# A two-layer perceiver on one core: first cross-attention on 64 rows, head copies without GpSimd, and the spread of a maximum issued ahead of small products

**Profile.** The page is one execution under the profiler, slowest core; times in us unless marked ns, Lnnn a source line. Parts: engine busy times, 40 slices in busy tenths (PEclk is TensorE's granted clock), DMA queues, the critical chain, the costliest instruction groups (busy, mean ns, idle before and its releaser), DMA issues.

```text
span 356.3 us, 7810 instructions
## 1 busy us (share of the span) xinstructions
PE 280.6 (79%) x3060; PEld 170.3 (48%) x3061; DVE 236.2 (66%) x576; ACT 172.4 (48%) x311; POOL 56.0 (16%) x181
## 2 busy tenths in 40 slices
PE   0019494979997998699999996767999999858954
PEld 0003331536363777554445553254656666544742
DVE  4988599977879968449633445576567776265634
ACT  3769597765547555340100000537687877802430
POOL 3203030800000120110002002122122222102002
PEclk9999768799999999899999998788699999975975
DMA  6990000000004999591000000000000000000001
GB/s 169 242 378 8 1 2 0 1 3 2 0 4 84 210 219 238 158 368 20 0 0 0 0 2 0 1 0 2 3 4 5 6 4 6 4 2 1 4 2 29
DMA packets 6320, 19.41 MB, mean 54 GB/s; under 512 B 1156, under 2 KB 2692, under 8 KB 5252
## 3 DMA queue, kind: packets, MB, share of 16 engines
q1 hardware_dynamic: 6277, 18.82, 19.5%
HBM read 12.07 MB, written 0.26 MB: 35 GB/s over the span
## 4 chain that ended last, share of the span: by engine, by line
PE 60%; DVE 26%; ACT 8%; issue 3%; POOL 1%; DMA 1%; DVEq 0%; ACTq 0%
PE PS L1099 56%; DVE sm L743 3%; DVE sm L691 3%; DVE big L798 2%; ACT big L426 2%; PE PS L1288 2%; DVE w L901 2%; DVE sm L900 1%; DVE yq L749 1%; DVE yq L989 1%; DVE yq L807 1%; POOL rstd L322 1%; ACT sa L426 1%; DMA x<-x_in 1%; ACT xT L535 1%
## 5 line engine op out<-in xcount | busy, mean ns | idle before, releaser
L1053 DVE TENSOR_REDUCE sm<-PS 128x1 f32<-128x512 f32 x64 | 42.8, 689 | 23.4 <-PE PS L1099 21.3
L426 ACT ACTIVATE big<-PS,cols,sm 128x512 f32<-128x512 f32 (+1 forms) x40 | 33.0, 866 | 3.3 <-PE PS L1099 2.8
L591 ACT ACTIVATE yq<-PS,sm 128x512 f32<-128x512 f32 x44 | 29.8, 687 | 9.8 <-PE PS L1099 9.1
L322 POOL TENSOR_TENSOR rstd<-veps,mhalf 128x1 f32<-128x1 f32 x24 | 12.6, 549 | 134.5 <-DVE veps L626 134.5
L1099 PE MATMUL PS<-sa,w 128*32 128x36 f32 (+1 forms) x320 | 30.8, 280 | 2.4 <-ACT w L558 2.4
L1099 PE MATMUL PS<-yq 128*128 128x384 f32 x96 | 31.1, 486 | 0.0
L1099 PE MATMUL PS<-big,yq 96*128 96x512 f16 x64 | 25.9, 411 | 5.3 <-DVE sm L1053 2.8
L1099 PE MATMUL PS<-yq,big 99*128 99x128 f16 x256 | 26.2, 226 | 4.8 <-issue 2.0
L535 ACT COPY xT<-PS 128x512 f32<-128x512 f32 x5 | 2.9, 588 | 51.6 <-PE PS L1288 51.6
L1099 PE MATMUL PS<-diag,ones 128*128 128x128 f32 x14 | 4.3, 398 | 28.8 <-DVE diag L671 19.7
L1099 PE MATMUL PS<-yq,tern 128*128 128x512 f16 (+1 forms) x48 | 22.4, 468 | 4.5 <-issue 2.2
(11 more groups left out here) (246 smaller groups left out, 570.6 us busy)
## 6 DMA issues: line engine op xcount, KB each, us to landing
big<-yq SPq DMA_DIRECT2D x24, 256.0 KB, 5.2
cx<-ctx_in SPq DMA_DIRECT2D x8, 384.0 KB, 11.2
w<-w_in SPq DMA_DIRECT2D x9, 256.0 KB, 4.3
yq<-w_in SPq DMA_DIRECT2D x1, 2304.0 KB, 10.5
wa<-wa_in SPq DMA_DIRECT2D x1, 1156.0 KB, 18.6
sa<-wx_in SPq DMA_DIRECT2D x1, 768.0 KB, 14.7
rows<-rows_in SPq DMA_DIRECT2D x1, 580.0 KB, 16.3
tern<-rows_in SPq DMA_DIRECT2D x1, 512.0 KB, 8.9
```

Of the source, the lines that this page charges most:

```text
L322: pool.tensor_tensor(rstd[:, t:t + 1], veps[:, t:t + 1], mhalf[:, t:t + 1], ALU.pow)\
L426: return nc.scalar.activation(o, i, func, bias=bias, scale=scale, **kw)
L591: nc.scalar.activation(pt(i), PS[:, ST_BANK[i % 2], :], ACT.Exp, scale=s1(M_ES))\
L1053: V.tensor_reduce(s1(M_MX + i % 8), PS[:, S_BANK[i % 3], :], AX, ALU.max, negate=True)\
```

**Timings so far.**

- runs: 360.36, 357.14, 362.20 us (median 360.36)
- profiled execution: 358.14 us, span 356.3 us, mean granted TensorE clock 0.91
- busy in the span: PE 280.6 us (79%), DVE 236.2 (66%), ACT 172.4 (48%), POOL 56.0 (16%)
- chain that ended last: PE 60%, DVE 26%, ACT 8%, issue 3%

**Reference program.**

```python
def bitnet_linear(x, W, b):
    w_scale = jnp.maximum(jnp.mean(jnp.abs(W)), 1e-05)
    qW = jnp.sign(W) * (jnp.abs(W) > 0.5 * w_scale).astype(W.dtype)
    i_scale = jnp.maximum(jnp.max(jnp.abs(x)), 1e-08) / 127.0   # over the whole tensor
    qx = jnp.clip(jnp.round(x / i_scale), -128.0, 127.0)
    return jnp.einsum('...i,oi->...o', qx, qW) * (w_scale * i_scale) + b
...
vis = bitnet_linear(dinov2_features, W_d2v, b_d2v)
image_embeds = bitnet_linear(vis, W_img, b_img)
fused = bitnet_linear(text_embeddings, W_txt, b_txt)
for Wa, ba in ((W_att0, b_att0), (W_att1, b_att1)):
    kv = bitnet_linear(image_embeds, Wa, ba)               # 64 columns
    k = jnp.concatenate([kv, kv], axis=-1)                 # the same 64 twice
    scores = jnp.einsum('bse,bpe->bsp', fused, k) * inv_sqrt_e
    attn = jax.nn.softmax(scores, axis=-1)
    fused = fused + 0.1 * jnp.einsum('bsp,bpe->bse', attn, k)
```

**Change tried.**

- In the third layer the second half of the context (chunks 8 to 15) is multiplied by the attention weights with the two heads' columns exchanged (`tern[:, 512:640]`, filled by `swap_heads` on DVE while it waits for the second layer's spread), with a scale and a bias exchanged in the same way (`M_WB`, `M_SCB`, `M_ATS`). So head j lies in rows 64j for tiles 0 and 1 and in the other 64 rows for tiles 2 and 3. The scores of tiles t and t + 2 are made as alternating products over 64 rows each, in two row halves of the array, and their tiles are handled in the order 0, 2, 1, 3. `mixed` multiplies 64 columns in place of 128, and the sum is read twice from PSUM. The zeros in `tmp` go.
- The head copies of POOL go: DVE writes three heads of kexp in the self-attentions; in the long attention ACT writes heads 2 and 3, between its query copies.
- The second layer's `spread_max` comes before the text, offset and bound products; the bound products go to the head of the third layer, ahead of its spread; the weight sums come first and use another bank.
- A tiny exponential after the GELUs; the flag loads of DVE and PE come before the queries.

```diff
+            def swap_heads():
+                dve.wait_ge(s["ternary"], 5)
+                dve.wait_ge(s["ld_cols"], 16)
+                V.tensor_copy(tern[:, 512:576], tern[:, 448:512])
+                V.tensor_copy(tern[:, 576:640], tern[:, 384:448])
+                V.tensor_copy(sm[0:64, M_ATS:M_ATS + 1], cols[64:128, K_ATT:K_ATT + 1])
+                V.tensor_copy(sm[64:128, M_ATS:M_ATS + 1], cols[0:64, K_ATT:K_ATT + 1])
...
                 if part == 0:
...
+                    V.tensor_copy(sm[0:64, M_WB:M_WB + 1], sm[0:64, M_WS + 4:M_WS + 5])
+                    V.tensor_copy(sm[64:128, M_WB:M_WB + 1], sm[64:128, M_WS + 3:M_WS + 4])
...
+                if layer == 2:
+                    V.tensor_tensor(s1(M_SCB), s1(M_WB), s1(M_SI + 2), ALU.mult)
...
             for j in range(2):
-                if j:
-                    V.memset(tmp[:, :, 0:64], 0.0)
-                else:
-                    V.memset(tmp[:, :, 64:128], 0.0)
-                V.tensor_tensor(tmp[:, :, 64 * j:64 * j + 64], fused[:, :, 0:64], fused[:, :, 64:128], ALU.add)\
-                    .then_inc(s["fk_tok"], 1)
+                for h in range(2):
+                    c = 64 * (j ^ h)
+                    V.tensor_tensor(tmp[:, 2 * h:2 * h + 2, c:c + 64], fused[:, 2 * h:2 * h + 2, 0:64],
+                                    fused[:, 2 * h:2 * h + 2, 64:128], ALU.add).then_inc(s["fk_tok"], 1)
...
-                for h in (0, 1):
+                for h in (0, 1, 3):
                     V.tensor_scalar(kexp[:, h, :], mix[:, :], hm[:, h:h + 1], None, ALU.mult).then_inc(s["k_evd"], 1)
...
+            nc.scalar.activation(s1(M_EXP0), s1(M_Z4), ACT.Exp)
             rows_to_features(3)
...
+            def last_heads(r):
                 act.wait_ge(s["lq_low"], r + 1)
-                affine(head_queries(r, 2), split_queries(r), scale=hm[0:96, 2:3]).then_inc(s["lq_e2"], 1)
+                for h in (2, 3):
+                    affine(head_queries(r, h), split_queries(r), scale=hm[0:96, h:h + 1]).then_inc(s["lq_e2"], 1)
+            long_queries(0)
+            long_queries(1)
+            last_heads(0)
+            long_queries(2)
+            last_heads(1)
+            long_queries(3)
+            last_heads(2)
+            last_heads(3)
...
+                    if layer == 2 and c >= NCH // 2:
+                        w = tern[:, 512:640]
...
-                for t in range(T):
+                for t in range(2):
                     if j:
-                        pe.wait_ge(s["kp_l"], t + 1)
+                        pe.wait_ge(s["kp_l"], t + 3)
                     for b in range(4):
-                        c = 128 * t + 32 * b
-                        last = mm(PS[32 * b:32 * b + 32, t, :], xT[:, c:c + 32], big[:, 0, chunk(4 * t + b)])
+                        for h in range(2):
+                            p0, c = 64 * (j ^ h), 128 * (t + 2 * h) + 32 * b
+                            last = mm(PS[32 * b:32 * b + 32, t + 2 * h, :], xT[p0:p0 + 64, c:c + 32],
+                                      big[p0:p0 + 64, 0, chunk(4 * (t + 2 * h) + b)])
                     last.then_inc(s["sc_ps"], 1)
...
-                            last = mm(PS[32 * b:32 * b + 32, MIX_BANK[t], 0:128],
-                                      wt[:, t, 128 * k + 32 * b:128 * k + 32 * b + 32],
-                                      big[:, 1, c:c + 64].unsqueeze(1).broadcast_to([128, 2, 64]),
+                            last = mm(PS[32 * b:32 * b + 32, MIX_BANK[n], 0:64],
+                                      wt[:, t, 128 * k + 32 * b:128 * k + 32 * b + 32], big[:, 1, c:c + 64],
                                       start=(k == 0), stop=(k == 3))
```

More of the change, by code:

```diff
@@ L444, in quantise, with ctx_evacuate @@
                            bias=sm[0:pn, M_MAG:M_MAG + 1]).then_inc(s["quant_act"], 1)
-            def ctx_evacuate(layer, bias, with_sum=False):
+            def ctx_evacuate(layer, bias, with_sum=False, swapped=None):
                 for c in range(NCH):
+                    scale = s1(M_SC + layer)
+                    if c >= NCH // 2 and swapped is not None:
+                        scale, bias = s1(M_SCB), swapped
                     act.wait_ge(s["ctx_mm"], NCH * layer + c + 1)
                     kw = {"accum_out": avg[:, c:c + 1]} if with_sum else {}
-                    affine(big[:, 0, chunk(c)], PS[:, c % 4, :], scale=s1(M_SC + layer), bias=bias, **kw)\
+                    affine(big[:, 0, chunk(c)], PS[:, c % 4, :], scale=scale, bias=bias, **kw)\
                         .then_inc(s["ctx_ev"], 1)
@@ L744, in _ @@
                     link(last)
-                last = global_scale(layer, 8 if layer == 0 else NCH, (M_WS, M_WS + 1, M_WA)[layer])
+                last = global_scale(layer, 8 if layer == 0 else NCH, (M_WS, M_WS + 1, M_WA)[layer],
+                                    swap_heads if layer == 1 else None)
+                if layer == 2:
+                    V.tensor_tensor(s1(M_SCB), s1(M_WB), s1(M_SI + 2), ALU.mult)
                 last.then_inc(s["scale_ready"], 1)
@@ L836, in _ @@
                 ternary_of((5 + j,))
[L837 to L840 removed]
+                for n, t in enumerate(PAIR_ORDER):
+                    dve.wait_ge(s["pv_ps"], T * j + n + 1)
+                    f = fused[:, t, :].rearrange("p (a n) -> p a n", a=2)
+                    V.scalar_tensor_tensor(f, PS[:, MIX_BANK[n], 0:64].unsqueeze(1).broadcast_to([128, 2, 64]),
+                                           s1(M_RD + t), f, ALU.mult, ALU.add).then_inc(s["pv_read"], 1)
                 dve.wait_ge(s["pv_read"], T * j + T)
@@ L982, in _ @@
             add_bias(R_BO)
+            link(V.memset(diag[:, 64:128], 0.0))
+            dve.wait_ge(s["flag_ok"], 1)
+            in_bounds = dve.value_load(flags[0:1, 0:1], min_val=0, max_val=1)
             for r in range(R):
@@ L1143, in _ @@
                     transpose_rows(6, qb, identb[:, :], 1).then_inc(s["txt_tp"], 1)
+                    pe.wait_ge(s["wabs"], 2)
+                    mm(PS[:, 7, 128:130], ones[:, :], s1(M_ABS + 5, 2)).then_inc(s["ws_ps"], 1)
+                elif layer == 2:
+                    pe.wait_ge(s["bound_in"], 1)
+                    pe.wait_ge(s["ctx_sums"], 1)
+                    mm(PS[:, 6, 0:128], ones[:, :], mix[:, 0:128])
+                    mm(PS[:, 6, 128:256], ones[:, :], mix[:, 128:256])
+                    mm(PS[:, 6, 256:256 + B], A("wv", DC + 1), csum[0:DC + 1, :]).then_inc(s["bound_ps"], 1)
+                spread_max()
                 if layer == 1:
@@ L1208, in transposed, with mixed @@
                     for k in range(4):
-                        last = nc.tensor.transpose(PS[:, 4 + t % 2, tile(k)], work[:, t, tile(k)], ident)
+                        last = nc.tensor.transpose(PS[:, 4 + n % 2, tile(k)], work[:, t, tile(k)], ident)
                     last.then_inc(s["sc_tp"], 1)
-                def mixed(t):
-                    if t % 2:
-                        pe.wait_ge(s["sc_teva"], 2 * j + t // 2 + 1)
+                def mixed(n):
+                    t = PAIR_ORDER[n]
+                    if n % 2:
+                        pe.wait_ge(s["sc_teva"], 2 * j + n // 2 + 1)
                     else:
-                        pe.wait_ge(s["sc_tev"], 2 * j + t // 2 + 1)
+                        pe.wait_ge(s["sc_tev"], 2 * j + n // 2 + 1)
                     for k in range(4):
```

85 lines of the change are left out of this document (31 added, 54 removed).

**Estimate beforehand.** The prediction took hand-overs between TensorE (60% of the chain) and VectorE (26%) as the bound; 2.65 - 0.4 + 2.6 + 0.2 + 2.3 + 0.4 = 7.75 us off 358.14 gave 350.4, stated as a 351.7 us median, range 346 to 356.

**Outcome.** The kernel now needs 2.5% less time.

The changed kernel takes **350.36 us** (median of 348.56, 350.63, 350.08 and 351.25; the kernel before beside it 359.6), a ratio of 0.975 [0.971, 0.979]; run again later, 350.28 (348.86 to 352.42), ratio 0.981 [0.968, 0.995]. The forecast was 351.7. The profiled execution took 348.56 us with a span of 346.7 (356.3 before), at a mean granted clock of 0.923.

A forecast was written before the change was run, and what follows sets the result against it.

The forecast's parts named there:

- 1 spread: Second layer: with the text and offset products behind it, the spread starts at about 39.70, 2.65 us earlier.
- 1 small copies and product: DVE's path: two one-column copies in the first weight scales and one third-layer product, 3 x 0.14, cost 0.4 us.
- 2 round 0, with the memset: First cross-attention round: transposition for the next round 1.55 us earlier, plus 0.1 for the memset before it.
- 2 round 1: Second cross-attention round: shorter scores and `mixed` bring DVE's second copy, and so the round's end, 0.99 us earlier.
- 3 keys of the first self-attention: Without POOL, three DVE copies take 1.3 us where two took 1.82; gain 0 to 0.5, taken as 0.2 us.
- 4 queries to the first long maximum: Start of long attention: without POOL's copies and the flag load in the way, 2.3 us earlier; bounds 1.2 and 4.
- 4 table load, from there to the first exponential: Long attention: the 1.28 us table load moves into ACT's earlier wait, gaining 0.4 us; bounds 0 and 1.28.
- the prediction's signs: Expected in the new profile, among others: second-layer spread at about 39.7, quantising at 41.3, round maxima in pairs, no POOL copies.
- lose it in the rounds: Rival: PE's clock falls in the two rounds, which then end about 13 us slower, 364.7 us; chance 0.05.
- ACT is not the bound: Rival: ACT becomes the bound of the long attention's queries, taking the 2.3 us back, 354.0 us; chance 0.13.
- the halves overlap: Rival held the opposite: row halves do not overlap in the rounds, -0.2 in place of 2.6, 354.5 us; chance 0.10.
- The first rival: PE keeps its 2.4 GHz clock in the long attention, saving a further 2.9 us, 348.8 us; chance 0.15.

**Why the prediction was right.**

The steps, forecast and as measured between the two profiles (an event's offset against the same event before):

| step | forecast | measured |
|---|---|---|
| 1 spread | 2.65 | 2.88 |
| 1 small copies and product | -0.4 | -0.47 (0.32 the copies) |
| 2 round 0, with the memset | 1.65 | 1.74 (the memset is in the rest) |
| 2 round 1 | 0.99 | 1.16 |
| 3 keys of the first self-attention | 0.2 | 0.17 |
| 4 queries to the first long maximum | 2.3 | 3.0 |
| 4 table load, from there to the first exponential | 0.4 | 0.4 |
| the rest, 0.1 to 0.3 at three places | 0 | 0.7 |
| sum (the prediction's rounds rounded to 2.6) | 7.75 | 9.6 |

- **The spread** waited for the text rows and the small products in front of it, and for nothing else: shown alone (2.79 from diagonal to quantising). The miss of 0.23 is the clock: its product took 0.54, since PE comes to it earlier, at a granted clock of 0.97 from 40.0 to 40.5 us, not the 0.77 that I carried over, which ran at 0.50. The product in the third layer cost nothing that shows: from the diagonal to the quantising 1.67 us there, 1.65 before. The 0.47 of the next step puts the spread at 40.17, not at 39.7 as the prediction's signs have it.
- **The rounds** went as argued: the overlap, DVE's four maxima as the new pace, 0.65 for `mixed`. Undone, they cost 2.4, which is the two rounds' 2.9 less the copies that go with them. The 0.15 that I added for issuing was too much: 1.20, not 1.29, so 0.06 over the 1.14 before; and `mixed` takes 1.08 with the old rounds, not 1.02.
- **The queries** were under-sized. DVE's period of 1.70 was right (222.28 to 223.98). I let its third and fourth r wait for ACT at 3.8 and 5.9 us behind the first; ACT's head pair and query copy together came every 1.89, not every 2.15, and they began at 3.41 and 5.26. What the step did not see is that its gain passes through PE: whether the value products behind the first scores run at half clock for part of the stage moves the first exponential by 0.95 with the same code. That is why undoing one half of the step (POOL, or the loads) shows 1.6 at the first maximum and 0 or 0.36 at the first exponential. It is luck for the sum that the two profiles set side by side, before and after, both have the slow stretch there: with the spread alone the first exponential came at 22.95, where the stage is that of before with 21.55.
- **The rivals.** PE did not keep its clock in the long attention (0.74 against 0.71) and did not lose it in the rounds (1.00); ACT is not the bound; the halves overlap. The first rival's mechanism was real, but for another change: held by 67 fillers in several stages, the clock is worth 8.7 us in all.
- The forecast for the median, 351.7, is 1.3 above 350.36, while the sum is 1.85 short. Part of that is luck: the 1.3 added for a profiled execution that was faster than the rest did its work only because the one after was faster than its own median as well, by 1.8. That a profile can shift by 1.5 us means that a sum over two of them is good to about that.

Left open: whether POOL's copies alone are worth anything in time (with them back the two pairs of kernels took 0.2 and 0.9 us more, neither apart), whether the early flag and table loads are, and why the clock fell behind the start of the long attention in some profiles and, with the same code there, not in others.

**What to carry to other kernels.**

Read a gain at the event where the next engine takes over, and again one stage later, and beside more than one profile: 1.6 us on VectorE were 0 or 0.9 eight microseconds further on, by whether TensorE ran there at half clock in the profile set beside it. Where the granted clock is under 1.00 and TensorE is on the path, try filling its waits with products that nobody reads before trimming other engines (8.7 us here). When products of two row halves feed a waiting engine, issue them in the order in which their signals are wanted.

**What the runs showed that I had not expected.**

- Score products of one row half passed waiting ones of the other: 16 products in 1.95 and 1.98 us in the two orders; the signal of the twelfth came 2.03 us after the start when four waiting products stood ahead of it, that of the eighth 1.18 when none did.
- 67 filler products raised the mean granted clock of the profiled execution from 0.913 to 0.978 and took 8.7 of 350.3 us away.
- One start of the long attention, in five profiles: the clock fell in its value products in three of them, and its first exponential came at 18.06 to 18.12 in these and at 17.15 in the other two.
